# Zero rows up to 128 under the 17-row and 48-row matmuls of a graph network kernel

**Profiler page.** One profiled execution on the slowest core, in us unless ns is written; L12 is line 12 of the kernel. 1 busy time (PEld: TensorE's weight loads), 2 busy tenths in 40 slices (PEclk: granted clock), 3 DMA queues, 4 the chain that ended last, 5 costly groups with the idle time before them and its releaser, 6 DMA issues. The chain is left out here.

```text
span 2527.3 us, 49714 instructions
## 1 busy us (share of the span) xinstructions
PE 2027.3 (80%) x14407; PEld 1696.3 (67%) x14407; DVE 1658.3 (66%) x4964; ACT 1076.7 (43%) x2412; POOL 1242.6 (49%) x1298
## 2 busy tenths in 40 slices
PE   4466667647999988998788897888817999999997
PEld 2355546446877766776666676666615988989887
DVE  7355454451676666667777667777783688888876
ACT  3344444424454433334344332333233555555553
POOL 1534434437565567556676550000043577777771
PEclk9555555555686665555766556666656899999998
DMA  7699544527565444444554432222013344444442
GB/s 203 158 224 215 141 131 127 134 77 209 156 189 159 135 129 137 113 118 118 141 140 130 113 96 70 53 69 53 18 34 85 92 117 123 119 122 125 117 125 49
DMA packets 349301, 307.28 MB, mean 122 GB/s; under 512 B 45814, under 2 KB 312902, under 8 KB 349038
## 3 DMA queue, kind: packets, MB, share of 16 engines
q1 hardware_dynamic: 300039, 192.76, 30.7%
q0 software_dynamic: 45696, 108.91, 14.6%
q10 hardware_dynamic: 3305, 2.44, 0.4%
HBM read 171.68 MB, written 132.32 MB: 120 GB/s over the span
## 5 line engine op out<-in xcount | busy, mean ns | idle before, releaser
L638 POOL DMA_INDIRECT scr_rec<-arena,posi x408 | 395.3, 969 | 393.8 <-ACT arena L760 277.6
L1167 PE MATMUL bank<-arena 128*125 128x129 f32 x2048 | 519.3, 407 | 21.2 <-DVE arena L1597 18.4
L641 POOL DMA_INDIRECT scr_rec<-arena,posi x408 | 394.3, 966 | 233.9 <-ACT arena L763 124.0
L679 POOL DMA_INDIRECT arena<-scr_PP,srcg x408 | 403.0, 988 | 180.9 <-issue 160.1
L1167 PEld LDWEIGHTS bank<-arena 128*125 128x125 f32 x2048 | 411.9, 285 | 59.5 <-DVE arena L1597 26.9
L1597 DVE TENSOR_SCALAR arena<-cst,arena 128x125 f32<-128x125 f32 x1024 | 300.0, 356 | 38.9 <-issue 34.9
L1615 DVE SCALAR_TENSOR_TENSOR zacc<-zacc,arena,bank 125x129 f32 x512 | 178.1, 348 | 210.9 <-PE bank L1167 122.5
L1582 DVE TENSOR_REDUCE arena<-bank 125x2 f32<-125x512 f32 x256 | 176.3, 689 | 54.1 <-PE bank L1138 48.8
L770 ACT COPY arena<-bank 128x384 f32<-128x384 f32 x136 | 58.6, 484 | 342.5 <-PE bank L1069 342.5
L829 ACT ACTIVATE arena<-arena 125x8 f32<-125x8 f32 x64 | 13.5, 210 | 448.3 <-DVE arena L1640 448.3
L1069 PE MATMUL bank<-wt,eat 17*128 17x128 f32 x816 | 181.0, 400 | 16.9 <-ACT arena L763 16.9
(11 more groups left out here) (312 smaller groups left out, 4038.6 us busy)
## 6 DMA issues: line engine op xcount, KB each, us to landing
arena<-scr_rec SPq DMA_DIRECT2D x32, 1064.0 KB
arena<-scr_rec SPq DMA_DIRECT2D x32, 1056.0 KB
arena<-scr_rec SPq DMA_DIRECT2D x64, 512.0 KB
arena<-scr_rec SPq DMA_DIRECT2D x68, 360.0 KB
scr_rec<-fillrow SPq DMA_DIRECT2D x52, 261.0 KB, 7.8
scr_rec<-fillrow SPq DMA_DIRECT2D x8, 1696.5 KB
scr_rec<-arena,posi POOLq DMA_INDIRECT x816
scr_rec<-fillrow SPq DMA_DIRECT2D x52, 132.0 KB, 3.3
```

What stands on the lines that cost most here:

```text
L638: pool.indirect_dma_start(rec[0], bass.IndirectOffsetOnAxis(ap=posi[:, t:t + 1], axis=0), recr[u % NR][:, k, :], None).then_inc(s_sc[u % N ...
L641: pool.indirect_dma_start(recw, bass.IndirectOffsetOnAxis(ap=posi[:, t:t + 1], axis=0), recr[u % NR][:, k, 0:RW], None).then_inc(s_sc[u % ...
L679: pool.indirect_dma_start(g1[g % GB][:, D * k:D * (k + 1)], None, scr["PP"][0:TN, :], bass.IndirectOffsetOnAxis(ap=srcg[:, t - HALF:t - HA ...
L1167: mm = pe.matmul(o, prob[:, k, :], rows[t % ROWS][:, k, 0:D + 1], start=(k % 2 == 0), stop=(k % 2 == 1))
```

**Old kernel.**

| what | value |
|---|---|
| median of 3 runs | 2519.95 us (2501.21 to 2530.02) |
| profiled execution | 2529.14 us, span 2527.3 us |
| mean granted TensorE clock | 0.684 |
| TensorE matmul busy | 2027.3 us, 80% |
| VectorE / GpSimd / ScalarE busy | 1658.3 / 1242.6 / 1076.7 us |
| 2000 to 2480 us | TensorE busy 458.61 us, granted clock 1.00 |
| 680 to 760 us | TensorE busy 74.64 us, granted clock 0.80 |
| 300 to 600 us, matmuls of line 1069 | 288, busy 70.03 us, granted clock 0.51 |
| memset of one row of `eat` in the setup | 1338 ns |

**Reference program.**

```python
# layer 0: attention over the edges of one src
H = X @ W.T
e_ij = leaky_relu((H @ a_src)[src] + (H @ a_dst)[dst], 0.2)
logits = M_w * e_ij
seg_max = segment_max(logits, src)
ex = exp(logits - seg_max[src])
Z = segment_sum(H[dst] * (ex / segment_sum(ex, src)[src])[:, None], src)
x = x + elu(layernorm(Z + X) * gamma + beta)
# layer 1: messages in two directions, first and second half of the edges
m = concat([x[src], edge_attr, req])
h = relu(m @ W1 + b1) @ W2 + b2          # W1f.. for one half, W1b.. for the other
x = x + relu(((1 + eps) * x + segment_sum(h_f, dst) + segment_sum(h_b, dst)) @ Wu + bu)
```

**Modification.** The operands of the three matmuls get 128 partitions each. `sel3` and `eat` grow, `lrow` leaves the arena for a tile of its own, and rows beyond 48 or 17 are set to zero once; `wt` is cleared before its rows are loaded, so the loads wait on that. Columns and the number of matmuls stay.

```diff
-        sel3 = sb("sel3", [3 * ST, ST], BF16)
+        sel3 = sb("sel3", [P, ST], BF16)
+        lrow = sb("lrow", [P, P], BF16)
-        eat = [sb(f"eat{k}", [EA + 1, 2 * UE], F32) for k in range(2)]
+        eat = [sb(f"eat{k}", [P, 2 * UE], F32) for k in range(2)]
...
             sp.dma_start(wtmp, a["w"]).then_inc(s["wcol"], 16)
+            sp.wait_ge(s["zpd"], 1)
             for dst, src in (
                 (wt[1:EA + 1, 5 * D:6 * D], a["W1f"][D:D + EA, :]), (wt[1:EA + 1, 6 * D:7 * D], a["W1b"][D:D + EA, :]),
...
-                act.copy(lrow, bank[6][0:3 * ST, P:2 * P]).then_inc(s["lr"], 1)
+                act.copy(lrow[0:3 * ST, :], bank[6][0:3 * ST, P:2 * P]).then_inc(s["lr"], 1)
...
                     mm = pe.matmul(bank[k // 3][:, D * (k % 3):D * (k % 3 + 1)],
-                                   eat[n % 2][0:EA + 1, UE * (u % 2) + P * k:UE * (u % 2) + P * (k + 1)],
-                                   wt[0:EA + 1, 5 * D:6 * D], start=True, stop=True)
+                                   eat[n % 2][:, UE * (u % 2) + P * k:UE * (u % 2) + P * (k + 1)],
+                                   wt[:, 5 * D:6 * D], start=True, stop=True)
...
-                    mm = pe.matmul(o[:, P * k:P * (k + 1)], sel3[:, 4 * c + k:4 * c + k + 1].to_broadcast([3 * ST, R]),
-                                   lrow, start=False, stop=(k == 3))
+                    mm = pe.matmul(o[:, P * k:P * (k + 1)], sel3[:, 4 * c + k:4 * c + k + 1].to_broadcast([P, R]),
+                                   lrow[:, :], start=False, stop=(k == 3))
...
                             mm = pe.matmul(bank[0][:, P * k:P * (k + 1)],
-                                           eat[e % 2][0:EA + 1, P * (CT * (d % EB) + k):P * (CT * (d % EB) + k + 1)],
-                                           wt[0:EA + 1, 6 * D:7 * D], start=True, stop=True)
+                                           eat[e % 2][:, P * (CT * (d % EB) + k):P * (CT * (d % EB) + k + 1)],
+                                           wt[:, 6 * D:7 * D], start=True, stop=True)
...
+            signal("zpd", dve.memset(wt[:, 5 * D:7 * D], 0.0))
             for m in (dve.memset(onesf[:, :], 1.0), dve.memset(strip[:, :], 0.0), dve.memset(zrow[:, :], 0.0),
                       dve.memset(fillrow[:, :], 0.0), dve.memset(zpad, 0.0), dve.memset(sk, 0.0),
-                      dve.memset(newb[:, :, 0:1], NEVER), dve.memset(eat[0][0:1, :], 1.0),
-                      dve.memset(eat[1][0:1, :], 1.0)):
+                      dve.memset(newb[:, :, 0:1], NEVER), dve.memset(eat[0][:, :], 0.0),
+                      dve.memset(eat[1][:, :], 0.0), dve.memset(sel3[:, :], 0.0), dve.memset(lrow[:, :], 0.0)):
                 m.then_inc(s["dsteps"], 1)
...
+            for k in range(2):
+                link(dve.memset(eat[k][0:1, :], 1.0))
```

More of the change, by code:

```diff
@@ L221, in build @@
         sq_ = sb("sq_", [P, TURN * WIN], F32)
-        AR = 27680
+        AR = 27616
         arena = sb("arena", [P, AR], F32)
@@ L263, in build @@
         lp = take(3 * ST // 2).bitcast(BF16).rearrange("p (j k) -> p j k", j=3)
-        lrow = take(P // 2).bitcast(BF16)[0:3 * ST, :]
         gs = take(ST)
@@ L426, in _ @@
                 sp.dma_start(dst, src).then_inc(s["wl1"], 16)
-            sp.wait_ge(s["zpd"], 1)
+            sp.wait_ge(s["zpd"], 2)
             sp.dma_start(hrow[3 * N:3 * NH, :].rearrange("(p k t) c -> p k (t c)", p=P, k=3),
@@ L1005, in _ @@
             pe.wait_ge(s["wl1"], 16 * 7)
-            pe.wait_ge(s["zpd"], 1)
+            pe.wait_ge(s["zpd"], 2)
             pe.matmul(bank[1][0:1, 0:2 * D], wt[0:REQ, 2 * D + 2:2 * D + 3], wt[0:REQ, 3 * D:5 * D], start=True, stop=False)
@@ L1379, in _ @@
                 dve.sem_inc(s_use[r], 1)
+            signal("zpd", dve.memset(wt[:, 5 * D:7 * D], 0.0))
             for m in (dve.memset(onesf[:, :], 1.0), dve.memset(strip[:, :], 0.0), dve.memset(zrow[:, :], 0.0),
                       dve.memset(fillrow[:, :], 0.0), dve.memset(zpad, 0.0), dve.memset(sk, 0.0),
-                      dve.memset(newb[:, :, 0:1], NEVER), dve.memset(eat[0][0:1, :], 1.0),
-                      dve.memset(eat[1][0:1, :], 1.0)):
+                      dve.memset(newb[:, :, 0:1], NEVER), dve.memset(eat[0][:, :], 0.0),
+                      dve.memset(eat[1][:, :], 0.0), dve.memset(sel3[:, :], 0.0), dve.memset(lrow[:, :], 0.0)):
                 m.then_inc(s["dsteps"], 1)
-            n_step[0] += 9
+            n_step[0] += 11
             dve.wait_ge(s["dsteps"], n_step[0])
+            for k in range(2):
+                link(dve.memset(eat[k][0:1, :], 1.0))
             link(dve.memset(strip[:, NC - 1:NC], 1.0))
@@ L1505, in _ @@
             floor_div(iota_p, iota3, 3.0)
-            link(dve.tensor_tensor(sel3[:, :], ident[0:3 * ST, 0:ST], ident[0:3 * ST, ST:2 * ST], ALU.add))
-            link(dve.tensor_tensor(sel3[:, :], sel3[:, :], ident[0:3 * ST, 2 * ST:3 * ST], ALU.add))
+            link(dve.tensor_tensor(sel3[0:3 * ST, :], ident[0:3 * ST, 0:ST], ident[0:3 * ST, ST:2 * ST], ALU.add))
+            link(dve.tensor_tensor(sel3[0:3 * ST, :], sel3[0:3 * ST, :], ident[0:3 * ST, 2 * ST:3 * ST], ALU.add))
             link(dve.tensor_scalar(bcol, bcol, iota3, None, ALU.add))
```

**Predicted.** The prediction took TensorE, busiest in the middle stage and mostly at its lower clock, as what the change can move. Its sum was 2520 - 77 (turns) - 5 (first stage) - 3 (last) + 4 (setup), about 2440 us, range 2345 to 2530.

**Effect.** The changed kernel takes 2338.59 us (median of 10 runs, 2329.0 to 2343.97) against 2517.21 us before (median of 10). A median here is over all runs of a kernel, while a ratio leaves out runs in the chip's slower state. The profiled execution spans 2336.3 us, 191 us less than that of before, at a mean granted clock of 0.758 instead of 0.684.

What follows compares the result with a forecast made beforehand.

Steps and rivals of the forecast that it cites:

- The clock follows the rows: Middle stage: if the clock follows how much of the array works, more rows lift it from 0.62 to about 0.75.
- What a turn gains: Middle stage: each turn was to lose 1.2 us through the higher clock, 77 us over 64 turns.
- The forecast's own rows: Middle stage, short profile windows: 20 us a turn at a clock of 0.50, 14.5 us at 0.83.
- VectorE's and GpSimd's own work: Middle stage: other engines' work was to hold back part of what the clock gives a turn; no separate size.
- Most in the first third: Middle stage: the clock was to rise most in its first third, where both kinds of padded matmuls run.
- First and last stage: First stage waits on transfers, stays near the low clock, gains 5 us; last, already at full clock, gains 3 us.
- The 4 us for larger clearing of tiles: Setup: larger memsets and weight loads behind one of them were to add 3 to 5 us, 4 in the sum.
- The low clock of the middle stage: Middle stage, about 600 to 1850 us: TensorE's granted clock was read as 5 to 7 tenths of full.
- The way to the other side: Clock ignores zero rows, 1024 weight loads lengthen 39 ns each: 40 us, 2563 us at worst; slower by over 1%: 0.08.

**Why the prediction was wrong in size and right in direction.**

The main cause: zero rows under the 48-row and 17-row matmuls lift TensorE's granted clock where it was mostly at 1.2 GHz. The 64 turns are the middle stage, in each of which 16 columns of edges pass through the attention; a quarter is 16 turns, and the edge attributes' matmuls run beside the first 12 or 13 turns of quarter 1. The turns' mean clock rose from 0.62 to 0.76 and their time fell from 1217 to 1052 us, 165 of the 191 us between the two profiled executions. With all of the change but the padded operands the kernel took 2529.68 us and had a clock of 0.681; with them 2338.59 us and 0.758.

**The clock follows the rows: right, but for one quarter.** The forecast was a rise from 0.62 to about 0.75 in the turns; it is 0.76. Padding the logit rows (48 to 128) alone lifts all four quarters of the turns and gives 2383.38 us. Padding the edge attributes (17 to 128) alone lifts the first stage and quarter 1 and gives 2433.52 us. Both on 96 rows give 2361.31 us. The exception is quarter 1: with only the edge attributes padded its clock was 0.95, and with both padded 0.85, so more rows there came with less clock. Each of these has one profiled execution, and no run here shows why.

TensorE's busy share doesn't put the stretches in order. From 1000 to 1160 us, all engines, before (first) and after:

```profile
1000.00:1160.00 160.00, 145.81 (x958) 116.61 (x958) 110.36 (x388) 59.20 (x151) 91.00 (x94) 0.50 0.41 114
```

```profile
1000.00:1160.00 160.00, 125.96 (x1106) 107.35 (x1107) 123.80 (x446) 69.08 (x172) 110.64 (x114) 0.70 0.50 136
```

Before, TensorE was busy 145.81 of the 160 us at a clock of 0.50; after, 125.96 us at 0.70. A low clock itself makes matmuls last longer, so that alone proves little; but with only the edge attributes padded TensorE was busy 89% of the time from 612 to 808 us at 1.00 and 90% from 980 to 1156 us at 0.50. The Trainium skill, page "TensorE: Matmul & The Clock Gate", section "What's actually happening", says that the gate is set by how busy TensorE has been lately. Read as the profile's busy share, that doesn't hold here; the rows at work, zero ones too, move the clock at an equal number of matmuls. The same section has two states, 1.2 and 2.4 GHz, and the clock records here hold only 0.5 and 1.0.

**What a turn gains: the step that failed.** The sum gave a turn 1.2 us for the rise of the mean clock, 77 us in all; a turn lost 2.6 us (165 over 64). The forecast's own rows, 20 us a turn at a clock of 0.50 and 14.5 us at 0.83, make 2.2 us for the rise of 0.13 that was expected, 139 us in all, and that would have put the time near 2377 us. It took about half of that, for two reasons: short windows count turns coarsely, and VectorE's and GpSimd's own work holds part of the gain back. The first reason was good. A turn is better taken from VectorE's first one-hot operation of it to that of the next turn (16 of them, on the matrices that the products multiply by). So taken, turns took 20.2 us at 0.50 but 16.4 to 16.8 us, not 14.5, at 0.81. The second counted for little, as the next paragraph shows. And the gain doesn't go by the mean clock. Of turns without the edge attributes' matmuls, those at 0.50 took 20.2 us and one at 0.92, in the kernel with only the edge attributes padded, 15.1 us. A straight line between them makes 1.4 us of the rise by 0.12 and 0.11 in quarters 2 and 3, and a turn there lost 2.2 and 2.5 us. In turns with the edge attributes' matmuls beside them, 23.3 to 25.7 us at 0.50 (before the change) stand against 15.1 to 15.7 us at full clock (only the edge attributes padded), far more than the 20 and 14.5 us of the forecast's rows; quarter 1 lost 3.4 us a turn.

**VectorE and GpSimd held the turns back less than was taken.** VectorE's two operations that wait for TensorE, in the turns of quarters 2 to 4, before (first) and after; behind the second bar stands the idle time before them, then what ended it:

```profile
L1615 DVE SCALAR_TENSOR_TENSOR zacc<-zacc,arena,bank 125x129 f32 x385 | 134.1, 348 | 136.0 <-PE bank L1167 89.6 <-issue 26.6 <-DVE zacc L1615 9.8
L1582 DVE TENSOR_REDUCE arena<-bank 125x2 f32<-125x512 f32 x192 | 132.4, 690 | 35.5 <-PE bank L1138 31.0 <-issue 0.5
```

```profile
L1619 DVE SCALAR_TENSOR_TENSOR zacc<-zacc,arena,bank 125x129 f32 x386 | 133.4, 346 | 74.0 <-PE bank L1168 31.3 <-issue 23.1 <-DVE zacc L1619 9.8
L1586 DVE TENSOR_REDUCE arena<-bank 125x2 f32<-125x512 f32 x192 | 131.0, 684 | 7.1 <-PE bank L1139 6.4
```

VectorE's waits for TensorE fell from 120.6 us (89.6 and 31.0) to 37.7 us (31.3 and 6.4), 83 of the 111 us that these three quarters lost. The operations themselves stayed within 6 ns of their 348 and 690 ns. GpSimd was busy 358 of the 906 us before. Only after the change do TensorE's products wait noticeably for VectorE's accumulation, 34.8 us.

**Where in a turn the high clock falls.** This is why a mean of 0.7 was enough. Whole turns, counted by their 16 one-hots, none with the edge attributes' matmuls; the number behind the bracket is the granted clock. Before the change:

```profile
913.60:932.60 19.00, 4.58 (x16) 0.68 0.48 130
1016.90:1037.10 20.20, 4.82 (x16) 0.50 0.43 117
1179.20:1195.80 16.60, 4.58 (x16) 0.81 0.52 144
1229.10:1246.70 17.60, 4.72 (x16) 0.69 0.53 136
1304.30:1324.50 20.20, 4.58 (x16) 0.58 0.44 127
```

After the change:

```profile
916.10:933.10 17.00, 4.75 (x16) 0.70 0.53 141
```

At 0.58 a turn is as long as at 0.50. The full clock there lasted 3.4 us and began 15 us into the turn, when TensorE had little to do, 1.85 us in 3.20 us (all engines):

```profile
1319.20:1322.40 3.20, 1.85 (x28) 1.45 (x25) 2.20 (x7) 2.08 (x7) 1.77 (x3) 1.00 0.29 114
```

After the change it lasts 6.8 us and begins 5 to 6 us into the turn, TensorE is busy 80% of it, and a turn takes 17.0 us. The place counts at equal length too. Before the change and in the kernel with all but the padded operands, two turns in which 6.8 us of full clock began 4.7 us in took 17.7 and 17.6 us; two in which they began 9.6 us in took 19.1 and 19.7 us. No run moves that stretch by itself, so this part of the account rests on comparing turns.

In the changed kernel the clock alternates inside each turn of quarters 2 and 3. All engines in two neighbouring parts, then the padded matmuls of line 1139 alone, then the products of line 1168 alone:

```profile
893.80:903.80 10.00, 8.26 (x53) 7.04 (x54) 7.11 (x27) 6.88 (x15) 7.82 (x8) 0.50 0.73 202
904.00:910.70 6.70, 5.36 (x67) 4.54 (x65) 6.21 (x23) 0.53 (x4) 5.12 (x6) 1.00 0.18 59
...
893.80:903.80 10.00, 0.63 (x4) 0.66 (x4) 0.50 0.73 202
904.00:910.70 6.70, 1.18 (x12) 1.11 (x12) 1.00 0.18 59
...
893.80:903.80 10.00, 3.38 (x12) 2.87 (x12) 0.50 0.73 202
904.00:910.70 6.70, 3.33 (x20) 2.58 (x20) 1.00 0.18 59
```

In 6.7 us at full clock lie 12 of the 16 padded matmuls and 20 of the 32 product instructions of a turn.

**Most in the first third: right for the clock, wrong for the time.** Both kinds of padded matmuls run in quarter 1, and the clock rose most there, by 0.19 against 0.11 or 0.12 elsewhere. Yet it lost 54 of the 165 us; the other three lost 36, 41 and 35 us, twice as much together. The two paddings do not add up there: the logit rows alone take 38 us off quarter 1, the edge attributes alone 67 us, both 54 us. By whole kernels, 5.9% and 3.9% alone make 7.2% together.

**First and last stage: small terms, too small.** The first stage was given 5 us and lost 19: its clock rose from 0.51 to 0.57, and it is the edge attributes that do it (20 us alone, nothing with the logit rows alone). The last stage was given 3 us and lost 7, again with the edge attributes. The 4 us for larger clearing of tiles were right: the first matmul on the edge attributes begins at 103.0 us instead of 99.5 us, and at 102.4 to 103.2 us in the four other kernels with the larger tiles.

**The low clock of the middle stage: read a little too low.** The forecast gave it as 5 to 7 tenths; the page's slices have an 8 in it, at 695 to 758 us.

**The way to the other side: it did not come.** The forecast named longer weight loads as the danger, 39 ns each, from a 48-row load of 187 ns and a 128-row load of 226 ns. Those two means mix stretches of different clock. At full clock the load in question grew from 131 to 136 ns, and the matmul behind it didn't get slower (it covers 98 ns after 109 ns).

**What to carry to other kernels.**

Where TensorE is busy, its granted clock is mostly 0.5 and some of its matmuls contract over few rows, zero rows below them can lift the clock for every matmul around them. At the same clock the padded matmuls themselves took no longer here, and 1024 matmuls raised from 48 to 128 rows gave 5.9% by themselves. Don't price a clock rise by its mean alone. One turn of the loop near either level gives the most that can be had (20.2 us at 0.50 and 15.1 us at 0.92 here), and what comes of it depends on the work that the high stretches cover: a mean of 0.58 gave nothing, 0.70 gave 3.2 us. How long the other engines wait for TensorE shows how much room there is. And don't add up two such changes in one stretch: in quarter 1 both together gave less than one of them alone.

**What the runs showed that was not expected.**

- With 96 rows the turns ran as with 128 (1058 and 1052 us), but the first stage did not: 522 us at a clock of 0.52, against 510 us at 0.57 with 128 rows and 528 us at 0.51 before. In the first stage the last 32 rows mattered. No run here shows why.
- In quarter 1 of the turns, the kernel with the logit rows padded on top of the edge attributes was slower than the one without them, 257 us at a clock of 0.85 after 244 us at 0.95. This too is open.
- The alternation locked to the turn: after the change, from 876.6 us on, stretches at the low clock of 10.2 or 10.3 us began every 17.1 us, sixteen in a row by the clock records. Before, the clock stayed low for up to 187.7 us at a time in quarter 2.
